# ScalarE takes half of the first attention's exponentials straight from PSUM, some norms move to GpSimd, tiny VectorE steps change form

## What was changed

For each unit the eight heads in PSUM banks 0 and 1 no longer go through VectorE's subtraction (`subA`): ScalarE reads each head's 77 scores in PSUM and takes the exponential with the negated maximum as its bias (`expA`, eight instructions). The other eight heads keep the subtraction (`subB`, now an addition of the negated maximum), and their exponential covers 616 columns. The scale is folded into the key blocks (`blk`); the second attention has an unscaled copy (`blk1`) of its own, and the step that uses it, `kblk1s`, moves to shortly before block 3's routing. The scores of a unit become one step `sc` that waits for both halves. The norms of x blocks 1, 2 and 3 and of x1 block 0 go from ScalarE to GpSimd (`hnormp`, `znormp`). Three small VectorE operations with a scalar operand become operations on two tensors, one operand broadcast. `ORDER` is written anew for all engines; its start and two other places are shown.

```diff
-CONSTS = dict(centre=P, before=P, prio=E, prec=PART * NT, notfirst=1, heads=H, headrow=D, lastrow=P)
+CONSTS = dict(centre=P, before=P, prio=E, prec=PART * NT, notfirst=1, blk1=HG, heads=H, headrow=D, lastrow=P)
...
+            e.memset(eps[:], EPS).then_inc(s["ones_set"], 1)
...
+            def hnormp(j):
+                e.wait_ge(s["x_rstd"], 2 * j + 2)
+                hold(e, "h_turned", j)
+                for b in range(B):
+                    e.tensor_scalar(xn[:, b], xs[:, j, b], rstd["x"][:, b:b + 1], shift["x"][:, b:b + 1], ALU.mult, ALU.add).then_inc(s["h_xn"], 1)
+
+            def znormp(j):
+                e.wait_ge(s["z_rstd"], 2 * j + 2)
+                hold(e, "z_turned", j)
+                for b in range(B):
+                    e.tensor_scalar(zt[:, b], x1[:, j, b], rstd["z"][:, b:b + 1], shift["z"][:, b:b + 1], ALU.mult, ALU.add).then_inc(s["z_n"], 1)
...
-                hold(e, "s_made", 2 * B * (j - 1))
+                hold(e, "s_made", B * (j - 1))
...
+            def expA(u):
+                hold(e, "s_max", 2 * u + 1)
+                hold(e, "t_turned", 3 * (u - 1))
+                for h in range(2 * HG):
+                    ins = e.activation(e0[:, u % 2, h * KEYS:(h + 1) * KEYS], scores_ps[:, h // HG, h % HG], ACT.Exp, bias=top0[:, u % 2, h:h + 1])
+                ins.then_inc(s["s_expA"], 1)
+
             def exp(u):
-                e.wait_ge(s["s_subA"], u + 1)
                 e.wait_ge(s["s_subB"], u + 1)
                 hold(e, "t_turned", 3 * (u - 1))
-                e.activation(e0[:, u % 2], s0[:, u % 2].rearrange("p h k -> p (h k)"), ACT.Exp, scale=SCALE).then_inc(s["s_exp"], 1)
+                e.activation(e0[:, u % 2, 2 * GW:], s0[:, u % 2, 2 * HG:].rearrange("p h k -> p (h k)"), ACT.Exp).then_inc(s["s_exp"], 1)
...
             def kblk1s(_):
                 e.wait_ge(s["k1_copied"], 1)
-                hold(e, "early_in", 16)
+                hold(e, "consts_in", 16)
                 e.tensor_tensor(kblk1[:], k1[:, None, :].broadcast_to([P, HG, KEYS]),
-                                C["blk"][:, :, None].broadcast_to([P, HG, KEYS]), ALU.mult).then_inc(s["kblk1_made"], 1)
+                                C["blk1"][:, :, None].broadcast_to([P, HG, KEYS]), ALU.mult).then_inc(s["kblk1_made"], 1)
...
+                hold(e, "ones_set", 4)
...
-                e.tensor_scalar(veps[k][:], mv[k][:, :, 1], EPS, None, ALU.add).then_inc(s[name], 1)
+                e.tensor_tensor(veps[k][:], mv[k][:, :, 1], eps[:].broadcast_to([P, len(srcs)]), ALU.add).then_inc(s[name], 1)
...
             def mx(i):
                 u, n = divmod(i, 2)
-                e.wait_ge(s["s_made"], 2 * u + n + 1)
-                e.tensor_reduce(top0[:, u % 2, 8 * n:8 * n + 8], scores_ps[:, 2 * n:2 * n + 2], AX, ALU.max).then_inc(s["s_max"], 1)
-
-            def subA(u):
-                e.wait_ge(s["s_max"], 2 * u + 1)
-                hold(e, "s_exp", u - 1)
-                e.tensor_tensor(s0[:, u % 2, 0:8].rearrange("p (g i) k -> p g i k", g=2), scores_ps[:, 0:2],
-                                top0[:, u % 2, 0:8].rearrange("p (g i) -> p g i", g=2)[:, :, :, None].broadcast_to([P, 2, HG, KEYS]),
-                                ALU.subtract).then_inc(s["s_subA"], 1)
+                hold(e, "s_made", u + 1)
+                e.tensor_reduce(top0[:, u % 2, 8 * n:8 * n + 8], scores_ps[:, 2 * n:2 * n + 2], AX, ALU.max, negate=True).then_inc(s["s_max"], 1)
 
             def subB(u):
                 hold(e, "s_max", 2 * u + 2)
                 hold(e, "s_exp", u - 1)
                 e.tensor_tensor(s0[:, u % 2, 8:16].rearrange("p (g i) k -> p g i k", g=2), scores_ps[:, 2:4],
                                 top0[:, u % 2, 8:16].rearrange("p (g i) -> p g i", g=2)[:, :, :, None].broadcast_to([P, 2, HG, KEYS]),
-                                ALU.subtract).then_inc(s["s_subB"], 1)
+                                ALU.add).then_inc(s["s_subB"], 1)
...
-                    e.tensor_scalar(gd[:], lg[:, 0], gmx[:, 0:1], None, ALU.subtract).then_inc(s["g_d"], 1)
+                    e.tensor_tensor(gd[:], lg[:, 0], gmx[:, 0:1].broadcast_to([P, E]), ALU.subtract).then_inc(s["g_d"], 1)
...
-                e.tensor_scalar(ohg[:, t], oh[:, t, 0], gval[:], None, ALU.mult).then_inc(s["g_done"], 1)
+                e.tensor_tensor(ohg[:, t], oh[:, t, 0], gval[:].broadcast_to([P, E]), ALU.mult).then_inc(s["g_done"], 1)
-            def scores(n):
-                def f(u):
-                    j, b = divmod(u, B)
-                    hold(e, "kblk0_made", b + 1)
-                    hold(e, "h_qT", j + 1)
-                    bank_free(e, ("Sa", "Sb")[n], f"{('sa', 'sb')[n]}@{u}")
-                    for g in (2 * n, 2 * n + 1):
-                        ins = mm(psS[:, g, 0:GW], q0T[32 * g:32 * g + 32, j % 2, b], kblk0[32 * g:32 * g + 32, b].rearrange("p i k -> p (i k)"),
-                                 start=True, stop=True)
-                    ins.then_inc(s["s_made"], 1)
-                return f
+            def scores(u):
+                j, b = divmod(u, B)
+                hold(e, "kblk0_made", b + 1)
+                hold(e, "h_qT", j + 1)
+                bank_free(e, "Sa", f"sc@{u}")
+                bank_free(e, "Sb", f"sc@{u}")
+                for g in range(G):
+                    ins = mm(psS[:, g, 0:GW], q0T[32 * g:32 * g + 32, j % 2, b], kblk0[32 * g:32 * g + 32, b].rearrange("p i k -> p (i k)"),
+                             start=True, stop=True)
+                ins.then_inc(s["s_made"], 1)
 
 
             def eturn(n):
                 def f(u):
-                    hold(e, "s_exp", u + 1)
+                    hold(e, "s_expA", u + 1)
+                    if n:
+                        hold(e, "s_exp", u + 1)
...
-    Sa=dict(sa=("s_subA", 1, 0), qSa=("S_kept", 2, -1)),
-    Sb=dict(sb=("s_subB", 1, 0), qSb=("S_kept", 2, 0), hS=("hS_kept", 0, 1), hwt=("hw_T", 0, 1), hatm=("hat_set", 0, 1), hx=("x3_made", 0, 1)),
+    Sa=dict(sc=("s_expA", 1, 0), qSa=("S_kept", 2, -1)),
+    Sb=dict(sc=("s_subB", 1, 0), qSb=("S_kept", 2, 0), hS=("hS_kept", 0, 1), hwt=("hw_T", 0, 1), hatm=("hat_set", 0, 1), hx=("x3_made", 0, 1)),
...
-ORDER = """hstats@0 masks@0 hroot@0 k0m@0 fillT0@0 k0c@0 fillT1@1 fillT1@2 fillT1@3 fillM0@4 fillM1@5 fillM1@6 fillM0@7 hshift@0 kstand@0 hnorm@0 vm@0
-vkeep@0 hturn@0 hstats@1 fillT0@8 hT@0 hq@0 kblk@0 hroot@1 fillT0@9 hqT@0 vs0@0 kblk@1 kblk@2 sa@0 sb@0 xbias@0 vmask@0 fillM1@10 mx@0 vs1@0
-mx@1 k1m@0 vs2@0 hshift@1 subA@0 hnorm@1 subB@0 sa@1 vmask@1 sb@1 exp@0 mx@2 fillT1@11 hturn@1 mx@3 k1c@0 ta@0 hT@1 vmask@2 subB@1 ca@0 tb@0
...
+ORDER = """hstats@0 hroot@0 hshift@0 masks@0 hnorm@0 k0m@0 vm@0 k0c@0 hturn@0 fillT0@0 hT@0 fillM0@1 vkeep@0 fillT0@2 hstats@1 hq@0 fillT1@3 hqT@0
+fillT1@4 vs0@0 kstand@0 hroot@1 hshift@1 kblk@0 hnormp@1 vmask@0 sc@0 kblk@1 k1m@0 mx@0 vs1@0 mx@1 expA@0 vs2@0 vmask@1 subB@0 hturn@1 k1c@0
+vmask@2 hT@1 sc@1 kblk@2 exp@0 mx@2 ta@0 tb@0 ca@0 mx@3 expA@1 tc@0 subB@1 hq@1 hstats@2 cc@0 sc@2 exp@1 wmix@0 hroot@2 cb@0 ta@1 wgm@0 ca@1
+tb@1 mx@4 wgcc@0 hqT@1 tc@1 v@0 hshift@2 mx@5 expA@2 hnormp@2 kblk@3 subB@2 cc@1 nm@0 cb@1 sc@3 exp@2 mx@6 ta@2 xbias@0 hturn@2 ca@2 mx@7
...
+yturn@3 fillM0@31 oT@3 fillT0@32 fillM0@33 kblk1s@0 lg@3 yroot@3 fillT1@34 gate@3 fillM0@35 fillT1@36 fillT0@37 fillT1@38 fillT1@39
...
-    early = np.concatenate([np.eye(P, dtype=f32), (part[:, None] % 32 // HD == np.arange(HG)).astype(f32), wk0, wq0], axis=1)
+    early = np.concatenate([np.eye(P, dtype=f32), (part[:, None] % 32 // HD == np.arange(HG)).astype(f32) * f32(SCALE), wk0, wq0], axis=1)
...
+            (part[:, None] % 32 // HD == np.arange(HG)).astype(f32),
```

More of the change, by code:

```diff
@@ L86, in build @@
         power = sb("power", [P, B])
+        eps = sb("eps", [P, 1])
         warm_in = sb("warm_in", [P, P], BF16)
@@ L414, in half @@
                 e.tensor_scalar(rg[:], er[:], 0.5, 0.5, ALU.mult, ALU.add).then_inc(s["f_half"], 1)
-            walk(e, dict(hroot=hroot, xbias=xbias, zroot=zroot, zbias=zbias, qk=qk, total=total, yroot=yroot, uroot=uroot, vroot=vroot, froot=froot, ynorm=ynorm, xown=xown, less=less, x2p=x2p, weigh=weigh, half=half))
+            walk(e, dict(hnormp=hnormp, znormp=znormp, hroot=hroot, xbias=xbias, zroot=zroot, zbias=zbias, qk=qk, total=total, yroot=yroot, uroot=uroot, vroot=vroot, froot=froot, ynorm=ynorm, xown=xown, less=less, x2p=x2p, weigh=weigh, half=half))
         @block.scalar
@@ L609, in acts @@
                 e.activation(kk[:], ka[:], ACT.Square).then_inc(s["f_sq"], 1)
-            walk(e, dict(hnorm=hnorm, znorm=znorm, k0c=k0c, k1c=k1c, wgcc=wgcc, wt=wt, w12c=w12c, hT=hT, hqT=hqT, exp=exp, ca=ca, cb=cb, cc=cc, aT=aT, zTc=zTc,
+            walk(e, dict(hnorm=hnorm, znorm=znorm, k0c=k0c, k1c=k1c, wgcc=wgcc, wt=wt, w12c=w12c, hT=hT, hqT=hqT, expA=expA, exp=exp, ca=ca, cb=cb, cc=cc, aT=aT, zTc=zTc,
                          mexp=mexp, mT=mT, oT=oT, gexp=gexp, gTc=gTc, yTc=yTc, mbc=mbc, lT=lT, q1c=q1c, keepS=keepS, exp1=exp1, pc=pc,
```

(66 more changed lines are left out.)

## The computation

```python
x = x + L0_xattn(layernorm(x), ctx, mask)    # 16 heads of 8, softmax over 77 keys
x = x + L0_ffn(layernorm(x))                 # attention over the 4 batches (4 heads of 32), norm, top-1 of 8 experts with a capacity, norm
x = x + L1_xattn(layernorm(x), ctx)          # 16 heads, softmax over the 32 largest of 77 scores
x = x + L1_ffn(layernorm(x))                 # token shift, sigmoid gate, squared relu

# L0_xattn, where most of the change acts
scores = einsum('bnlh,bnph->bnlp', qm, km) / sqrt(HEAD_DIM)
scores = where(mask, scores, -1e8)
attn = softmax(scores, axis=-1)
out = einsum('bnlp,bnph->bnlh', attn, vm)
```

## Baseline

| | |
|---|---|
| time, median of 3 | 245.85 us (245.39 to 245.94) |
| time of the profiled execution | 244.67 us |
| span of its slowest core | 242.9 us (others 239.5 to 241.3) |
| granted TensorE clock of that core, mean | 0.958 of full speed |

### Its profile

How to read it: one execution, slowest core, us unless ns; L and a number is a source line. 1 busy time by engine, 2 the same in 40 slices (tenths; PEclk the granted TensorE clock), 3 DMA queues, 4 the chain that set the end, 5 groups by cost and what they waited for, 6 DMA issues and landing times.

```text
span 242.9 us, 3949 instructions; the slowest of 8 cores (239.5 to 242.9 us)
## 1 busy us (share of the span) xinstructions
PE 198.3 (82%) x1266; PEld 136.0 (56%) x1266; DVE 202.2 (83%) x783; ACT 90.4 (37%) x200; POOL 88.9 (37%) x108
## 2 busy tenths in 40 slices
PE   5296999999999999898979988676777665778584
PEld 4144667789688959786869863233432211344373
DVE  0769868998989999999895669998579999999962
ACT  2042657676755955436440470210003020151031
POOL 0103010051252478149666664663126050241110
PEclk9589599999999999999995999999999999999999
DMA  2969910000000000000000000000000000000000
GB/s 61 186 252 348 395 39 0 4 0 3 0 0 3 1 0 3 0 3 0 1 3 3 0 0 0 3 0 1 0 0 0 4 0 1 0 0 1 0 3 22
DMA packets 2660, 8.13 MB, mean 33 GB/s; under 512 B 635, under 2 KB 1360, under 8 KB 2384
## 3 DMA queue, kind: packets, MB, share of 16 engines
q1 hardware_dynamic: 2208, 7.26, 9.1%
q10 hardware_dynamic: 432, 0.63, 0.9%
HBM read 7.75 MB, written 0.13 MB: 32 GB/s over the span
## 4 chain that ended last, share of the span: by engine, by line
DVE 47%; PE 34%; issue 8%; DMA 4%; POOL 3%; ACT 2%; SPq 0%; DVEq 0%; ACTq 0%; POOLq 0%
PE psM L1129 8%; DVE w1T L919 8%; DVE top L917 7%; PE psS L1106 5%; PE psM L1157 4%; PE psT L1117 4%; DMA ctx_sb<-in_ctxT 4%; DVE macc L844 3%; DVE vals L790 2%; DVE sc L767 2%; DVE top L711 2%; PE psT L1020 2%; DVE s L716 2%; PE psM L1169 1%; PE psM L1143 1%
## 5 line engine op out<-in xcount | busy, mean ns | idle before, releaser
L1129 PE MATMUL psM<-vblk,pT 128*128 128x81 f32 (+1 forms) x320 | 40.3, 282 | 1.8 <-ACT pT L498 1.8
L1129 PEld LDWEIGHTS psM<-vblk,pT 128*128 128x128 f32 (+1 forms) x320 | 39.0, 200 | 4.1 <-ACT pT L498 2.9
L1309 PE MATMUL psT<-warm_in 128*128 128x512 bf16 x84 | 22.2, 381 | 9.9 <-DVE top L917 5.1
L711 DVE TENSOR_REDUCE top<-psS 128x8 f32<-128x616 f32 x32 | 24.7, 793 | 4.2 <-PE psS L1106 3.8
L342 POOL TENSOR_TENSOR prod<-qkv 128x512 f32<-128x512 f32 x16 | 20.1, 1272 | 18.7 <-DVE qkv L760 14.6
L1117 PE MATMUL psT<-early,e 128*128 128x128 f32 (+1 forms) x160 | 24.8, 284 | 0.3 <-ACT pT L498 0.2
L1117 PEld LDWEIGHTS psT<-early,e 128*128 128x128 f32 (+1 forms) x160 | 19.0, 147 | 8.0 <-issue 5.8
L481 ACT ACTIVATE e<-s 128x1232 f32<-128x1232 f32 x16 | 19.5, 1225 | 2.2 <-DVE s L723 2.0
L1309 PEld LDWEIGHTS psT<-warm_in 128*128 128x128 bf16 x84 | 6.7, 99 | 23.0 <-DVE top L917 9.9
L318 POOL TENSOR_TENSOR rstd_x<-veps_x,power 128x4 f32<-128x4 f32 x4 | 4.1, 1019 | 42.5 <-DVE veps_x L697 42.5
L1106 PE MATMUL psS<-kblk,q0T 32*128 32x308 f32 x128 | 15.5, 488 | 3.0 <-DVE s L716 3.0
(11 more groups left out here) (255 smaller groups left out, 405.3 us busy)
## 6 DMA issues: line engine op xcount, KB each, us to landing
w1T<-in_w1T SPq DMA_DIRECT2D x1, 2064.0 KB
w<-in_w SPq DMA_DIRECT2D x1, 2048.0 KB
xs<-in_x SPq DMA_DIRECT2D x3, 256.0 KB, 12.7
weights<-in_weights SPq DMA_DIRECT2D x1, 644.0 KB, 12.6
rows<-in_rows SPq DMA_DIRECT2D x1, 576.0 KB, 14.4
for_values<-in_value ACTq DMA_DIRECT2D x1, 314.5 KB, 9.7
consts<-in_consts SPq DMA_DIRECT2D x1, 292.5 KB, 13.3
xs<-in_x ACTq DMA_DIRECT2D x1, 256.0 KB, 6.3
```

Source lines behind the costliest of these rows:

```text
L711: e.tensor_reduce(top0[:, u % 2, 8 * n:8 * n + 8], scores_ps[:, 2 * n:2 * n + 2], AX, ALU.max).then_inc(s["s_max"], 1)
L1129: ins = mm(pv_thrice[:, :, at:at + VB], pT[0:CHUNK[c], u % 2, c], v[:, None, :].broadcast_to([CHUNK[c], 3, VB]), start=(c == 0), stop=(c = ...
L1309: mm(T0, warm_in[:], warm_in[:, None, :].broadcast_to([P, 4, P]), start=True, stop=True, skip_group_check=True)
```

## A guess before measuring

The prediction took TensorE, busy for 102 of 107 us in the attention, as the limit, with some 3.5 us to win there and nothing behind it: 245.85 - 3.5 = 242.3 us, range 238.5 to 248.0.

## On the chip

The edit saved 3.8% of the run time.

| | before | after |
|---|---|---|
| time, median of 4 | 245.75 us (245.39 to 245.94) | 237.13 us (235.11 to 245.9) |
| time of the profiled execution | 244.67 us | 235.11 us |
| span of its slowest core | 242.9 us | 233.3 us |

The ratio is 0.9619, with a 95% interval of 0.9562 to 0.9677: 3.8% faster, or 245.75 x 0.9619 = 236.4 us.

What follows compares the result with a forecast made beforehand.

Steps and rivals of the forecast that it cites:

- TensorE is busy for 102.1 of 107 us and its work is unchanged, so little can be won: Attention over 16 units, about 24 to 131 us: TensorE is left as the limit, so some 3.5 us are won.
- one average over three stretches: Attention from about 24 to 131 us, treated as one stage: 107 us over 16 units, 6.7 us per unit.
- falls to about 82 us: VectorE in the attention: one subtraction of 0.794 us per unit goes, 12.7 us in all, from 95.1 us busy.
- no longer sets the pace: VectorE in the attention: at about 82 us busy it stops being the limit, and the stage is left to TensorE.
- The price on ScalarE: Attention: 1.9 us more per unit, 30 us in all, less 6.6 us for moved norms; about 85 of 107 us busy.
- Eight small exponentials: ScalarE, each attention unit: eight exponentials of 77 columns take 2.4 us, plus 0.7 us for the other half.
- The feared case: Each small exponential costs 0.41 us, ScalarE reaches about 100 us, TensorE waits: 249.3 us; chance of slower 0.28.
- mostly where nothing waits: Sixteen norm instructions moved to GpSimd: slower there, 0.81 against 0.41 us each, but mostly with nothing waiting for them.
- stays as it is: Top-k on VectorE, behind the attention: unchanged, so nothing is won there.
- the two-tensor forms: Tiny VectorE steps changed to operations on two tensors: taken as worth under half a microsecond.

## Afterwards

### Why the prediction was wrong

It forecast 242.3 us (238.5 to 248.0); the kernel takes 236.4. The direction was right, the size wasn't: 9.4 us were gained and not 3.5.

**The main cause** is that two parts of the change need each other: the time that VectorE no longer spends on a subtraction, and the rest of the change (the rewritten order of steps, the exponentials straight from PSUM, the scores in one step, the moved norms). Neither wins alone.
- The rest without the time: the changed kernel with VectorE's time alone put back (13.2 us of additions that nobody waits for) took 246.0 us, ratio 1.0038 (0.9988 to 1.0088) to the kernel before. The gain was gone.
- The time without the rest: the kernel before with the subtraction of eight heads cut from 0.79 to 0.17 us, and nothing added elsewhere, gave a ratio of 0.9983 (0.9944 to 1.0023).
- Both together gave 0.9619 (0.9562 to 0.9677).
- Within the rest, the new order was made for the new exponentials: with the subtraction back on VectorE and one exponential over all heads, the changed kernel took 250.2 us, 2.2% more than the kernel before (1.3 to 3.1%). And the norms on GpSimd carry a good part of the gain: with them back on ScalarE the changed kernel took 240.5 us, ratio 0.9818 (0.9732 to 0.9905), and its span was 235.6 us in place of 232.3.

The old order with the exponentials from PSUM wasn't tried, nor the new order with nothing else changed, so the share of the order by itself isn't shown.

By stretch (medians over eight cores): the changed kernel with the subtraction still in it shortens the first four units of the attention (a unit is one block of 128 positions of one batch) from 29.1 to 27.6 us and the last two from 17.5 to 16.0, but lengthens the ten units between from 59.4 to 66.8. Handing the subtraction over brings these three to 23.5, 14.8 and 59.0. Of this, freeing VectorE's time accounts for 25.9 to 23.5, 15.7 to 14.8 and 63.6 to 59.0; the rest comes with the exponentials taken from PSUM; that a shorter chain from scores to transposes does it is argued and wasn't tried by itself.

Step by step:
- **"TensorE is busy for 102.1 of 107 us and its work is unchanged, so little can be won": the step that failed.** It let only TensorE's idle time be won and put the fall of its busy time at nothing. From the second unit's scores to the end of the last value product (medians over eight cores) the stage fell from 103.4 to 95.4 us. TensorE's idle time fell from 4.64 to 1.88 us, a gain of 2.8 where the forecast had 3.5. Its busy time fell from 98.8 to 93.5 us, and these 5.3 us are the larger part of the gain.
- **Where the busy time went** is shown in part. Before, a unit's scores were two steps of half a unit, each waiting for its own PSUM banks, and a half that ran alone held TensorE for 0.79 us, as long as a whole unit run at once (0.80). With both halves in one step the same 120 matmul records on core 3 took 12.0 us and not 14.1. The granted clock had a part as well: before, it stood at about half, the lower of its two levels, for 3.4 us early in the attention on seven cores (0.55 from 26.0 to 29.5 us on core 3) and for twice that on core 0; after, five of eight cores kept full clock through the first four units and passed them about 1 us faster than the three that didn't (23.5 against 24.5 to 24.7 us). On core 0, before, the last value product took 4.44 us at a granted clock of 0.52, after a wait of 1.8 us; on the other seven cores it took 2.5 to 2.7. What the other busy time was isn't taken apart.
- The forecast also took one average over three stretches. It holds in the middle, which took 59.4 us before and 59.0 after, and 59.4 with a relieved VectorE in the old order. For the last two units TensorE was busy for 15.0 of 17.5 us, and the 2.7 us won there are its idle time. For the first four units 5.6 us were won, 4.6 of them busy time. The Trainium skill, Perfetto Trace Analysis, "Identifying the Most-Contended Engine", says that a matmul's busy share is no good measure of how near TensorE is to its limit. This trace agrees: the share was 95% before, and the same units later took 10% less time (107 to 96 us on core 0).
- **The rewritten order got no price at all.** The forecast priced the operations and gave the order nothing. With the subtraction in place the rewritten kernel was 5 us slower than the old one (spans of 240.5 and 245.5 us), with the subtraction handed over it was 8 us faster (232.3). What in the order shortens the first units wasn't tried piece by piece. The trace shows one piece, which is work moved and not saved: block 2's query product, 1.1 us on TensorE, started at 41.95 us, ahead of unit 3's value product, and now starts at 45.80 us, behind it.
- **VectorE "falls to about 82 us": right** (80.7 in the same units), but "no longer sets the pace" was wrong. In the changed kernel each microsecond put back on VectorE costs 8.1/13.2 = 0.6 us of the span (232.3 to 240.4 us).
- **The price on ScalarE was too high, on the safe side.** Eight small exponentials were put at 2.4 us; they take 1.83 (29.3/16). ScalarE came to 72 us in the stage and not 85. The feared case, where each costs 0.41 us and ScalarE becomes the limit, didn't come: each adds 0.23 us.
- **Moved norms "mostly where nothing waits": their gain was missed.** A norm on GpSimd was put at 0.81 us, from an operation with a subtraction ahead of the product; it has a median of 0.45 us. With the norms back on ScalarE the changed kernel took 240.5 us, ratio 0.9818 against 0.9619, and the middle took 60.7 us, with ScalarE busy for 48.4 of them. In the old order the same move wins nothing (span 240.6 against 240.5 us).
- **The top-k "stays as it is": right**, 59.1 us from its first maximum to the end in both.

What stays open: what the order does by itself, which of its moves shorten the first units, and whether the two-tensor forms, put at under half a microsecond, are worth the last one (ratio 0.9674 without them, 0.9619 with them, intervals overlapping).
